# One-hot rows of a list kernel made graph by graph on VectorE, and TensorE released graph by graph

**Trace summary.** One profiled execution on the slowest core, in us unless ns is written; L12 is line 12 of the kernel. 1 busy time (PEld: TensorE's weight loads), 2 busy tenths in 40 slices (PEclk: granted clock), 3 DMA queues, 4 the chain that ended last, 5 costly groups with the idle time before them and its releaser, 6 DMA issues.

```text
span 741.8 us, 24854 instructions
## 1 busy us (share of the span) xinstructions
PE 643.7 (87%) x9162; PEld 603.2 (81%) x9162; DVE 533.5 (72%) x1721; ACT 548.8 (74%) x1011; POOL 484.3 (65%) x433
## 2 busy tenths in 40 slices
PE   3448677776977678999999999999999999999996
PEld 2448667775632447999999999999999999999996
DVE  6188879995668996766767767667677676676774
ACT  4589989996840776777777777777777777777773
POOL 8988778886502015767767677677676776776753
PEclk9769999998995658999999999999999999999999
DMA  6047667777800902222222222222222222223310
GB/s 177 0 124 211 189 184 214 215 227 229 254 28 2 7 8 78 70 65 73 69 70 70 66 71 70 63 69 70 70 69 64 73 69 67 70 70 68 62 32 1
DMA packets 82350, 68.37 MB, mean 92 GB/s; under 512 B 23824, under 2 KB 73126, under 8 KB 82246
## 3 DMA queue, kind: packets, MB, share of 16 engines
q1 hardware_dynamic: 69202, 37.89, 21.8%
q0 software_dynamic: 12400, 28.90, 14.3%
q10 hardware_dynamic: 644, 0.12, 0.1%
HBM read 41.57 MB, written 27.07 MB: 93 GB/s over the span
## 4 chain that ended last, share of the span: by engine, by line
PE 70%; ACT 8%; DMA 7%; DVE 5%; issue 4%; POOL 4%; SPq 1%; POOLq 0%; ACTq 0%; DVEq 0%
PE banks L818 58%; DMA adj_in<-in_adj 6%; PE banks L787 3%; ACT xd L568 3%; PE banks L825 2%; ACT pair_rows L594 2%; ACT relu L581 2%; PE banks L692 1%; PE banks L701 1%; PE banks L683 1%; PE banks L709 1%; PE banks L752 1%; PE banks L740 1%; ACT aggT L588 1%; PE banks L734 1%
## 5 line engine op out<-in xcount | busy, mean ns | idle before, releaser
L1141 DVE TENSOR_TENSOR hid_l<-banks,hid_h 128x1024 f16<-128x1024 f32 x155 | 189.8, 1225 | 132.6 <-ACT banks L662 132.6
L818 PE MATMUL banks<-xh,wts 128*128 128x128 f16 x2480 | 234.3, 220 | 1.9 <-DVE xl L1118 1.9
L660 ACT ACTIVATE hid_h<-banks 128x1024 f16<-128x1024 f32 x155 | 158.9, 1025 | 103.3 <-PE banks L818 103.3
L818 PE MATMUL banks<-wts,hid_h 128*128 x2480 | 233.0, 219 | 0.0
L818 PE MATMUL banks<-wts,hid_l 128*128 x1240 | 223.7, 219 | 0.0
L507 POOL DMA_INDIRECT out<-result,list_i x155 | 157.2, 1014 | 98.9 <-DVE result L1129 98.6
L818 PE MATMUL banks<-xl,wts 128*128 128x128 f16 x1240 | 216.8, 220 | 0.0
L499 POOL DMA_INDIRECT tile_row<-token_rows,list_i x155 | 159.5, 1029 | 83.7 <-issue 83.7
L818 PEld LDWEIGHTS banks<-xh,wts 128*128 x2480 | 197.8, 98 | 2.3 <-DVE xl L1118 2.3
L818 PEld LDWEIGHTS banks<-wts,hid_h 128*128 128x128 f16 x2480 | 190.6, 98 | 1.8
L662 ACT ACTIVATE banks<-banks 128x1024 f32<-128x1024 f32 x155 | 156.2, 1008 | 4.9
(11 more groups left out here) (195 smaller groups left out, 955.3 us busy)
## 6 DMA issues: line engine op xcount, KB each, us to landing
token_rows<-pair_rows SPq DMA_DIRECT2D x32, 512.0 KB, 3.9
x_in<-in_x SPq DMA_DIRECT2D x32, 256.0 KB, 3.7
adj_in<-in_adj SPq DMA_DIRECT2D x32, 256.0 KB, 4.1
tile_row<-token_rows,list_i POOLq DMA_INDIRECT x155, 2.9
out<-result,list_i POOLq DMA_INDIRECT x155, 2.3
w_f<-in_w SPq DMA_DIRECT2D x2, 1024.0 KB, 7.1
token_rows<-wab SPq DMA_DIRECT2D x1, 128.0 KB, 22.3
gnn_w_in<-in_gnn_w ACTq DMA_DIRECT2D x1, 64.0 KB, 3.1
```

What stands on the lines that cost most here:

```text
L660: act.activation(hid_h[:, u % 3], z, ACT.Gelu, scale=1.0 / WSCALE).then_inc(hh_ok, 1)
L818: last = pe.matmul(out, stationary, moving, start=start, stop=stop)
L1141: dve.tensor_tensor(hid_l[:, u % 3], z_u, hid_h[:, u % 3], ALU.subtract).then_inc(hl_ok, 1)
```

**Timings so far.**

| what | value |
|---|---|
| time, median of 3 runs | 742.82 us (742.48 to 745.39) |
| the profiled execution's own time | 743.53 us |
| its span in the profile | 741.8 us |
| TensorE matmul busy | 643.7 us (87%) |
| VectorE busy | 533.5 us (72%) |
| ScalarE busy | 548.8 us (74%) |
| share of L818 (experts) in the chain that ended last | 58% |
| share of L787 (sums of the lists) in that chain | 3% |

**Computes.**

```
x = x + gnn(layernorm(x), adj, W, b)       # 128 graphs of 128 nodes, 128 features
x = x + moe_ffn(layernorm(x), Wr, br, ln_g, ln_b, W1, b1, W2, b2)
# moe_ffn, for 16384 tokens and 8 experts:
logits = xt @ Wr + br
probs = softmax(logits)
top_p, top_idx = top_k(probs, 2)
weights = top_p / top_p.sum(-1)
h = gelu(einsum(xe, W1) + b1)              # hidden 512, exact gelu
y = einsum(h, W2) + b2
out = sum over the 2 chosen experts of weights * y
```

**Change tried.** Before, a round's one-hots are made by three large operations of VectorE on 16 (or 6) graphs at once: compare with the low number, compare with the high number, multiply by the token's number. After, each graph has its own 128-wide operation that compares and multiplies, with the graph's column of `lo` and of the numbers as per-partition scalars, and each graph of the VectorE share its own 156-wide comparison. ScalarE makes the steps of 8 graphs of each round in place of 10, and VectorE those of 8 in place of 6. TensorE waits for each graph's row in place of the whole round's. The tiles now lie graph by graph, so that a matmul reads them without a stride; two iota constants and two half-precision copies fall away.

```diff
--- before.py
+++ after.py
@@ -15,7 +15,7 @@
 TINY = 1.2e-38
 WSCALE = 64.0
 GPU = 4
-ACT_HI = 10
+ACT_HI = 8
 ACT_XN = 2
 WB = 16
 RING_A, RING_B = 6, 12
@@ -165,10 +165,9 @@
         ones_tw = sb("ones_tw", [P, P], F16)
         neg_half = sb("neg_half", [P, 4 * GPU])
         iota_e = sb("iota_e", [P, B, E], BF16)
-        iota_lo = sb("iota_lo", [P, P, WB], F16)
-        iota_ge = sb("iota_ge", [P, LISTS + 1, DVE_HI], F16)
+        low_no = sb("low_no", [P, P], F16)
         iota_hi = sb("iota_hi", [P, LISTS + 1], F16)
-        number = sb("number", [P, WB], F16)
+        number = sb("number", [P, WB])
         round_base = sb("round_base", [P, ROUNDS])
         gnn_w_in = sb("gnn_w_in", [P, P])
         gnn_v = sb("gnn_v", [P, P])
@@ -244,8 +243,6 @@
         tiles_i = sb("tiles_i", [P, PAIRS], I32)
         tiles_f = sb("tiles_f", [P, PAIRS])
         tiles_end = sb("tiles_end", [P, PAIRS])
-        lo_h = sb("lo_h", [P, B], F16)
-        hi_h = sb("hi_h", [P, B], F16)
 
 
         by_round = slots[:, :, :].rearrange("p q c -> p (q c)")
@@ -263,9 +260,9 @@
 
         with ExitStack() as early:
             from_before = sb("from_before", [P, B, PAIRS], F16, where=early)
-            lo_hot = sb("lo_hot", [P, 2, P, WB], F16, where=early)
+            lo_hot = sb("lo_hot", [P, 2, WB, P], F16, where=early)
             hi_step = sb("hi_step", [P, 2, ACT_HI, LISTS + 1], F16, where=early)
-            hi_ge = sb("hi_ge", [P, 2, LISTS + 1, DVE_HI], F16, where=early)
+            hi_ge = sb("hi_ge", [P, 2, DVE_HI, LISTS + 1], F16, where=early)
 
 
         tile_row = sb("tile_row", [P, RING_B, ROW])
@@ -303,7 +300,6 @@
             sem("r_" + n) for n in ("link", "pool_link", "gap", "exp", "share", "wab", "pairs", "count_ps", "count",
                                     "total_ps", "tiles", "tiles_ps"))
         before_ok, base_ok, slot_ps = (sem("r_" + n) for n in ("before", "base", "slot_ps"))
-        hot_eq = sem("r_hot_eq")
         slot_ok, hot_ok, step_ok, acc_ps, acc_used, list_ok, table_ok = (sem("r_" + n) for n in (
             "slot", "hot", "step", "acc_ps", "acc_used", "list", "table"))
         w1h_ok, w1l_ok, w2h_ok, w2l_ok = (sem("w_" + n) for n in ("w1h", "w1l", "w2h", "w2l"))
@@ -321,7 +317,7 @@
         SMALL = 8
         LEAN = 10
         W_LOAD, W_STEP = UNITS - 2, UNITS + 2
-        CONSTS = 15
+        CONSTS = 14
         SLOT_BANK = (4, 5, 6, 7, 0, 1, 2, 3)
         block = ctx.enter_context(nc.Block())
 
@@ -430,8 +426,7 @@
                                          base=0, pattern=[[1, P]], channel_multiplier=-1))
                 const(pool.memset(ones_h[:, :], 1.0))
                 for ap, pattern, base, per_row in ((iota_q, [[1, PAIRS], [0, B]], 0, 0),
-                                                   (iota_lo, [[1, P], [0, WB]], 0, 0), (iota_hi, [[1, LISTS + 1]], -1, 0),
-                                                   (iota_ge, [[1, LISTS + 1], [0, DVE_HI]], -1, 0),
+                                                   (low_no, [[1, P]], 0, 0), (iota_hi, [[1, LISTS + 1]], -1, 0),
                                                    (number[:, 0:ACT_HI], [[P, ACT_HI]], 1, 1),
                                                    (number[:, ACT_HI:WB], [[2 * P, DVE_HI]], 2 * P * ACT_HI + 2, 2),
                                                    (round_base, [[WB * P, ROUNDS]], 0, 0),
@@ -779,12 +774,12 @@
 
             for n in range(ROUNDS):
                 pe.wait_ge(acc_used, n + 1)
-                pe.wait_ge(hot_ok, n + 1)
                 for c in range(WB):
+                    pe.wait_ge(hot_ok, WB * n + c + 1)
                     if c < ACT_HI:
                         pe.wait_ge(step_ok, ACT_HI * n + c + 1)
-                    hi = hi_step[:, n % 2, c] if c < ACT_HI else hi_ge[:, n % 2, :, c - ACT_HI]
-                    pe.matmul(bank[3 + n % 2][:, 0:LISTS + 1], lo_hot[:, n % 2, :, c], hi,
+                    hi = hi_step[:, n % 2, c] if c < ACT_HI else hi_ge[:, n % 2, c - ACT_HI]
+                    pe.matmul(bank[3 + n % 2][:, 0:LISTS + 1], lo_hot[:, n % 2, c], hi,
                               start=(c == 0), stop=(c == WB - 1)).then_inc(acc_ps, 1)
 
             pe.wait_ge(tiles_ok, 2)
@@ -1041,26 +1036,21 @@
             then(last)
             then(dve.tensor_scalar(slot_i[:, :], s["slot"], FAR, None, ALU.add))
             then(dve.tensor_scalar(part_i[:, :], slot_i[:, :], P - 1, None, ALU.bitwise_and))
-            dve.tensor_copy(lo_h[:, :], part_i[:, :]).then_inc(acc_used, 1)
+            dve.tensor_copy(s["lo"], part_i[:, :]).then_inc(acc_used, 1)
             then(dve.tensor_scalar(slot_i[:, :], slot_i[:, :], P.bit_length() - 1, None, ALU.logical_shift_right))
             dve.tensor_copy(s["hi"], slot_i[:, :]).then_inc(acc_used, 1)
             dve.wait_ge(acc_used, 2)
-            dve.tensor_copy(hi_h[:, :], s["hi"]).then_inc(hot_eq, 1)
             dve.tensor_scalar(s["step_bias"], s["hi"], -1.0, 0.5, ALU.mult, ALU.add).then_inc(slot_ok, 1)
 
 
             def hot(n):
-                cols = slice(WB * n, WB * (n + 1))
                 ge(dve, acc_ps, WB * (n - 1))
-                dve.wait_ge(hot_eq, n + 1)
-                dve.tensor_tensor(lo_hot[:, n % 2], iota_lo[:, :, :],
-                                  lo_h[:, cols].unsqueeze(1).to_broadcast([P, P, WB]), ALU.is_equal).then_inc(hot_eq, 1)
-                dve.tensor_tensor(hi_ge[:, n % 2], iota_ge[:, :, :],
-                                  hi_h[:, WB * n + ACT_HI:WB * (n + 1)].unsqueeze(1).to_broadcast([P, LISTS + 1, DVE_HI]),
-                                  ALU.is_ge)
-                dve.wait_ge(hot_eq, n + 2)
-                dve.tensor_tensor(lo_hot[:, n % 2], lo_hot[:, n % 2],
-                                  number[:, :].unsqueeze(1).to_broadcast([P, P, WB]), ALU.mult).then_inc(hot_ok, 1)
+                for c in range(WB):
+                    g = WB * n + c
+                    if c >= ACT_HI:
+                        dve.tensor_scalar(hi_ge[:, n % 2, c - ACT_HI], iota_hi[:, :], s["hi"][:, g:g + 1], None, ALU.is_ge)
+                    dve.tensor_scalar(lo_hot[:, n % 2, c], low_no[:, :], s["lo"][:, g:g + 1], number[:, c:c + 1],
+                                      ALU.is_equal, ALU.mult).then_inc(hot_ok, 1)
 
             def keep_sums(n):
                 dve.wait_ge(acc_ps, WB * n + WB)
```

**Forecast.** VectorE was taken to bound the list stage, for which everything after waits: 245.4 + 30.2 (operations) + 1.8 (copies of sums) + 1.8 (experts' numbers) = 279.2 us, 6.6 us later, so 749.4 us, range 741 to 755 us.

**After the run.** New time over old: 1.009, so slower.

| kernel | median | lowest to highest | ratio to before, 95% interval |
|---|---|---|---|
| before | 742.65 us | 740.02 to 745.39 (4 runs) | |
| changed | 750.8 us | 749.0 to 751.58 (4 runs) | 1.009 (1.0054 to 1.0127) |

The changed kernel is slower by about 8 us, and 749.4 us had been forecast. The two profiled executions differ by as much: spans of 741.8 and 749.8 us.

The account below looks back on a forecast made before the run.

Parts of the forecast that it names:

- VectorE sets the pace of the list stage: List stage: VectorE, busy throughout, leads with 24 small operations a round, 3.8 us, eight rounds 30.2 us; TensorE close behind before.
- The price of one operation, 0.157 us: Small VectorE operation in the list stage: 60 ns fixed, 60 ns for the scalars, 35 to 40 ns for 128 to 156 elements.
- the forecast 30.2 us: List stage, VectorE's small operations: 24 x 0.157 = 3.8 us a round, eight rounds 30.2 us.
- The prediction's other comparison: Second loop: L1125, with a scalar from memory, lasts 60 ns longer than L1118 without one.
- The experts' numbers come into the open: End of list stage: nine small dependent operations, about 0.2 us each, no longer hidden behind the last round's matmuls, add 1.8 us.
- Everything ahead of the list stage unchanged: Before the list stage: the forecast sum starts the stage at 245.4 us, with no earlier start.
- The other side: List stage rival: scalars cost nothing, 0.10 us an operation, TensorE paces 2.75 us rounds, stage ends near 268, 738 us; faster 0.18.

**Why the prediction came out near, and where it was wrong.**

The direction, the engine in the lead and the total were right: 749.4 us forecast, 750.8 us measured. But the total came out near by luck, through two errors that nearly cancel: the list stage was forecast 9.0 us too short (33.8 us from the step bias to the start of the last copy, measured 42.8 us), and it began 7.5 us sooner than the forecast let it.

**VectorE sets the pace of the list stage: right.** The list stage is where the one-hot and step rows of 128 graphs are made and multiplied, in eight rounds of 16. The prediction let 24 small operations a round on VectorE take longer than the three wide ones and TensorE follow. In the changed kernel VectorE has no idle time in the stage, and TensorE's weight loads wait 17.6 us for the one-hot rows. The main cause of the slowdown is that VectorE now reads 320 per-partition scalars from memory on the critical path: the list stage went from 27.5 to 43.1 us. In two kernels whose last loop worked on the same fixed lists, so that the rows could hold anything, the stage took 43.1 us with the scalars from memory and 23.7 us with immediate constants in their place, and the time fell from 752.65 to 735.59 us: 19.4 us of stage, or 0.06 us for each of the 320. The change also moves two high rows a round from ScalarE to VectorE. By their measured 0.17 us that is 16 x 0.17 = 2.7 us of the stage, an estimate; the move was not tried by itself.

**The price of one operation, 0.157 us: the step that failed.** The prediction took 60 ns fixed, 60 ns for the scalars however many, and 35 to 40 ns for the elements. The runs show 60 ns for each scalar: with both of its scalars from memory, with one and with none, a low row took 0.223, 0.163 and 0.101 us; a high row took 0.17 us with its one scalar and 0.11 us with none. Only the low row, with two, was mis-sized much: 128 x 0.223 + 64 x 0.17 is 39.4 us, against the forecast 30.2 us. The error was made in reading the trace of the kernel before. A normalising operation of the first loop, with two scalars and 127 elements in fp32, went at 0.256 us from start to start; it was set beside the batch statistics at 0.193 us, and the 63 ns between them were taken as the price of both scalars. The fair partner was in the same trace: the step bias, the same kind of operation with immediates, with 0.13 us to the start of the operation behind it, for 128 elements (the prediction named this its distance from the operation ahead, which is 0.15 us). Against it the two scalars cost 0.126 us, 63 ns each, which is what the experiments found. The prediction's other comparison, two operations of the second loop that differ by 60 ns in duration (342 and 282 ns), has one scalar in the longer one, and so already spoke for 60 ns a scalar.

The Trainium skill, page "VectorE: DVE Perf Modes", section on the TRN2 errata, gives an operation from on-chip memory to on-chip memory 58 cycles at 0.96 GHz plus its elements divided by the speed-up, which for 128 half-precision elements at four a cycle is an estimate of 94 ns. The 0.101 us measured without scalars from memory is 7 ns above it and agrees in the main; the changed kernel's 0.223 us is more than twice that, and the runs put the difference on the scalars. The same section advises tiles of 512 elements or more, since each instruction pays its fixed time again. Here, 24 instructions of 128 or 156 elements without scalars make a shorter stage than three wide ones, of 936 and 2048 elements on two tensors each (23.7 against 27.5 us), so width alone did not decide.

**The experts' numbers come into the open: right.** Nine small dependent operations had been hidden behind the last round's matmuls and were forecast to cost 1.8 us. In the changed kernel they stand in the chain from 278.99 to 280.77 us, 1.8 us.

**Everything ahead of the list stage unchanged: wrong, and not thought of.** The prediction let the stage start where it had started. It started 7.5 us sooner. The diff drops two wide constants, and GpSimd made them (2.48 and 3.07 us) ahead of its first addition of the first loop, for which VectorE had been idle 18.82 us; that idle time fell to 13.54 us. With the two constants put back into the changed kernel, unread, it took 756.29 us (ratio to before 1.0157 against 1.009, about 5 us). With the constants made behind GpSimd's first loop in the kernel before, and nothing else changed, that kernel took 736.9 us, ratio 0.9897 (0.9857 to 0.9936), and its list stage kept its 27.5 us.

**The sum, as measured.** List stage +15.6 us, start of it -7.5 us, together 8.0 us by the rows, and the spans differ by 8.0 us. Of the 7.5 us, 5.2 us are the constants by GpSimd's timeline, and 0.1 us is one copy on VectorE that the diff drops ahead of the stage (one copy and not two: the other goes to single precision in place of half). The other 2.2 us arise between that addition and the one-hots of the pairs, where all kernels do the same work: it took 192.3 us before, 190.1 us after, and between 189.2 and 192.7 us over all seven traces, without regard to the constants. They are not assigned a cause.

**The other side: the operation rightly priced, with a false picture.** The prediction's rival was that scalars from memory cost nothing, an operation goes at 0.10 us, and the time is 738 us. With immediates the operation did go at 0.10 us and the kernel, with fixed lists behind it, took 735.6 us; but VectorE, not TensorE, still set the pace, and the stage began at 240.8 us in place of 245.5 us, so the nearness of the two times is in part luck too.

**What to carry to other kernels.**

Price a small VectorE operation by its per-partition scalars as well as by its width, and compare with an operation of the same kind, type and width; here each scalar from memory added 0.06 us to an operation that takes 0.10 us without any. When a diff drops or adds constants, look where they are made: set-up in program order ahead of an engine's first useful work is on the critical path while others wait for that engine. A forecast total that comes out right is no proof of its terms; compare the start and the length of the changed stage separately.

**What the runs showed of the hardware that was not expected.**

- A per-partition scalar read from memory adds about 0.06 us to a VectorE tensor-scalar operation, a second one the same again (0.101, 0.163, 0.223 us from start to start for 128 half-precision elements; 0.11 and 0.17 us with none and one for 156). Equality followed by a multiplication in one operation costs no more than the scalars it reads: with immediates for both, 0.101 us.
- 936 elements a partition took GpSimd 3.07 us to count and 2048 elements 2.48 us. The first has rows of six equal numbers, the second of sixteen, so a counting constant is not priced by its elements alone; the cause was not tried.
- With contiguous low rows a weight load of the list stage lasted 105 ns on average against 162 and 153 ns for the strided ones before, at granted clocks of 0.51 and 0.56 over most of the two stages. The layout was not changed by itself. The shorter loads bought nothing, as VectorE was in the lead.
